# A wait of GpSimd for TensorE's sums by tile ahead of each step's gathers in a graph network's edge blocks

### Which function is being tuned?

```python
for s in range(2):
    ce = concat([e, n[senders], n[receivers]], axis=-1)      # 64 + 64 + 64 features
    e = e + ln(silu(ce @ w0[s] + b0[s]) @ w1[s] + b1[s])     # an edge block
    agg = segment_sum(e, receivers, num_segments=12500)      # sums by receiver
    n = n + ln(mlp(concat([n, agg])))                        # a node block
```

### Which lines change?

In the blocks with `expand` GpSimd waits, before the gathers of a step, until the counter of the sums by tile shows that the step four in front of it is done. `L_GA` is 2 there, so in GpSimd's round j the step is m = j - 2, and `done(eng, p_seg, j, 6)` waits for a count of j - 5 = m - 3, which steps 0 to m - 4 make. In the first rounds, where the count would not be positive, no wait is made.

```diff
                     def step(j, i, b):
                         if stage(j, L_GA):
                             k = (b - L_GA) % 8
                             done(eng, v_ix, j, L_GA)
+                            if expand:
+                                done(eng, p_seg, j, L_GA + 4)
                             settle(eng, s_m[1])
                             for s in range(G):
                                 eng.indirect_dma_start(out=gt[k][:, s, :], out_offset=None, in_=table[:, :],
```

### Where does the old version spend its time?

How to read it: one execution, slowest core, us unless ns; L and a number is a source line. 1 busy time by engine, 2 the same in 40 slices (tenths; PEclk the granted TensorE clock), 3 DMA queues, 4 the chain that set the end, 5 groups by cost and what they waited for, 6 DMA issues and landing times. The chain is left out here.

```text
span 17875.3 us, 250948 instructions
## 1 busy us (share of the span) xinstructions
PE 10872.5 (61%) x60291; PEld 8825.6 (49%) x60291; DVE 7867.0 (44%) x23814; ACT 2931.1 (16%) x5120; POOL 12960.2 (73%) x13511
## 2 busy tenths in 40 slices
PE   0677777777333333333367777777766677766775
PEld 0566666666333333333355555555544555555553
DVE  2544444444211111111165555555555555555554
ACT  0233333333000000000021111111112111111111
POOL 1677777777677777777667777777767777777775
PEclk5566666666555555555578888787877877787777
DMA  1222222222111111111145555555544444444442
GB/s 63 63 68 69 68 69 69 68 69 68 40 13 13 13 13 13 13 13 13 12 112 155 154 154 155 155 156 155 155 108 120 130 128 131 128 132 128 129 129 57
DMA packets 1972908, 1565.57 MB, mean 88 GB/s; under 512 B 1281651, under 2 KB 1438711, under 8 KB 1970983
## 3 DMA queue, kind: packets, MB, share of 16 engines
q10 hardware_dynamic: 932800, 898.88, 15.5%
q0 software_dynamic: 446304, 295.04, 10.5%
q1 hardware_dynamic: 593455, 368.48, 7.7%
HBM read 956.61 MB, written 604.22 MB: 87 GB/s over the span
## 5 line engine op out<-in xcount | busy, mean ns | idle before, releaser
L715 POOL DMA_INDIRECT s_gt<-ta_d,s_ix x6448 | 6233.1, 967 | 2053.2 <-issue 1963.2
L877 PE MATMUL psw<-g_R,g_P 128*128 128x80 f32 (+1 forms) x12896 | 2910.4, 398 | 3580.3 <-DVE g_R L759 2613.4
L877 PEld LDWEIGHTS psw<-g_R,g_P 128*128 128x128 f32 x12896 | 2802.8, 329 | 4033.8 <-issue 4033.8
L715 POOL DMA_INDIRECT g_gt<-xs_d,g_ix x3224 | 3061.0, 949 | 1022.6 <-issue 982.8
L715 POOL DMA_INDIRECT g_gt<-ys_d,g_ix x3224 | 3057.6, 948 | 995.9 <-issue 982.8
L759 DVE TENSOR_TENSOR g_R<-g_gt,ew 128x128 f32<-128x128 f32 x806 | 247.7, 307 | 5080.9 <-DMA g_gt<-ys_d,g_ix 3378.5
L877 PEld LDWEIGHTS psw<-s_R,s_P 128*128 128x128 f32 x12896 | 1698.1, 204 | 584.1 <-issue 564.0
L856 PE MATMUL ps<-ident,s_gt 128*128 128x128 f32 x3224 | 699.4, 356 | 2065.5 <-DMA s_gt<-ta_d,s_ix 2063.8
L877 PE MATMUL psw<-s_R,s_P 128*128 128x64 f32 x12896 | 1617.9, 281 | 21.5 <-issue 17.8
L856 PEld LDWEIGHTS ps<-ident,s_gt 128*128 128x128 f32 x3224 | 452.9, 177 | 2305.0 <-issue 1518.5
L862 PE MATMUL ps<-s_Pt,s_Bw 128*64 128x128 f32 x12896 | 1275.0, 361 | 16.8 <-DVE s_Pt L749 16.8
(11 more groups left out here) (309 smaller groups left out, 12607.6 us busy)
## 6 DMA issues: line engine op xcount, KB each, us to landing
s_dl<-dl_d SPq DMA_DIRECT2D x404, 512.0 KB
seg_d<-s_sg ACTq DMA_DIRECT2D x806, 256.0 KB
seg_d<-g_sg ACTq DMA_DIRECT2D x403, 320.0 KB
z_d<-g_rT ACTq DMA_DIRECT2D x403, 256.0 KB
s_z<-z_d ACTq DMA_DIRECT2D x403, 256.0 KB
s_gt<-ta_d,s_ix POOLq DMA_INDIRECT x6448
s_Bw<-tb_d ACTq DMA_DIRECT2D x3224, 32.0 KB
s_Bw<-tb_d SPq DMA_DIRECT2D x3224, 32.0 KB
```

The lines of the kernel that those rows point to most:

```text
L715: eng.indirect_dma_start(out=gt[k][:, s, :], out_offset=None, in_=table[:, :], in_offset=bass.IndirectOffsetOnAxis(ap=ix[k][:, s:s + 1], a ...
L877: last = eng.matmul(psw[:, SP_ * t:SP_ * t + FS], P[k][:, s, :], R[k][:, s, :], start=True, stop=True)
```

### How fast was the old version?

| what | before |
| --- | --- |
| time, median of 3 runs | 17,874.91 us (17,873.65 to 17,890.51) |
| profiled execution, time / span | 17,877.06 / 17,875.3 us |
| PE, PEld, DVE, ACT, POOL busy | 61%, 49%, 44%, 16%, 73% |
| first edge block, gathers from | 9,097.4 us |
| second edge block, gathers from | 13,477.9 us |
| POOL busy, 9,300 to 13,300 us | 2,996.55 of 4,000 us |
| PE busy, same stretch | 2,936.60 us, granted clock 0.80 |
| POOL busy, 13,800 to 17,800 us | 2,988.31 of 4,000 us |
| PE busy, same stretch | 2,736.80 us, granted clock 0.79 |

### Did it help?

The edit cost 2.2% of the run time.

| what | before | after |
| --- | --- | --- |
| median time | 17,883.06 us | 18,265.95 us |
| ratio, 95% interval | | 1.0216 (1.0205 to 1.0227) |
| span of the profiled execution | 17,875.3 us | 18,285.3 us |

The kernel is 2.2% slower, 383 us by the medians and 410 us by the two profiled spans. The times of before in this table come from the runs beside the changed kernel.

The account below looks back on a forecast made before the run. GpSimd's gathers were taken to set the pace of both edge blocks. Nothing is removed and binding waits add 25 us, so the forecast was no measurable change: 17,900 us, range 17,868 to 17,985.

Parts of the forecast that it names:

- GpSimd bounds both blocks, and time it loses is lost: Both edge blocks: 6448 gathers of 967 ns, eight to a 10.3 us step; time GpSimd loses to waiting is lost.
- A wait that is met stays hidden: Before a step's first gather: GpSimd shows at most 0.30 us there, so a further met wait should stay hidden.
- One step in eight binds, by 0.25 us, 25 us in all: Edge blocks: of 806 steps, one in eight was taken to wait for the sums, by 0.25 us: 25 us.
- three samples: Sums against gathers four steps later: 1.4 us to spare (183/187), 2.9 us (198/202), binding by about 0.3 us (196/200).
- The 1 to 3 us to spare: Edge blocks: sums ended 1.4 us (first) and 2.9 us (second) before the gathers four steps later began.
- The strongest way to the other side: Edge blocks: late rows or TensorE cost 403 steps 0.25 us each, 100 us, 17,975 us; slower by over 0.2%: 0.40.

### Why was the prediction wrong?

The main cause: GpSimd sets the pace of both edge blocks, and with the new wait it stands still until TensorE has made the sums of the step four in front. TensorE makes these behind its wait for the rows of the step two in front. Those rows land late in every second step, because SyncE's 512 KB load of the receivers' offsets runs beside them. In the profiled execution 295 of the 806 steps stood still so, and lost 359 us of the 410 us between the two spans.

- *GpSimd bounds both blocks, and time it loses is lost.* Right. Its busy time and its idle time before the gathers account for 408 of the 410 us.
- *A wait that is met stays hidden.* Right. With the same wait one step looser (five in front), the time is 1.000 of before (0.999 to 1.0009).
- *One step in eight binds, by 0.25 us, 25 us in all.* This is the step that failed, and the mis-sized term. About three steps in eight bind (295 of 806 pause before their first gather), and a pause costs 1.2 us in the mean. The term was taken from three samples, and the trace of before already held more. Over all its steps, 301 of 806 began less than 0.78 us after the sums that they would have to wait for. If the steps of that trace are held up accordingly, with every other duration left as it was, GpSimd loses 161 us in the first block and 102 in the second: 263 us, 18,140 us in all, outside the range that was given.
- *The 1 to 3 us to spare are all usable.* They are not. In the trace of after, no step that waited begins its gathers less than 0.77 us after the end of the sums, and the prediction set this release at zero. That was the larger part of the error in the term: with the release at zero the same reckoning over all steps gives 64 + 29 = 93 us, which would still have lain inside the range.
- *The strongest way to the other side: every second step loses 0.25 us.* The pattern was right and the size was not. In the first block 161 of the 162 pauses fall on odd steps, in the second all 133 on even ones.
- The rest, from 263 to 410 us, has three parts. Some 96 us are pauses beyond that reckoning (359 us against 263), 90 of them in the first block: what the wait did to itself. There the stretch from an odd step's last gather to the sums behind it grew from 10.3 to 10.75 us in the mean. Of these 0.45 us, 0.34 are rows that come later (3.9 us after the last gather before, 4.25 after), and 0.10 the part of TensorE's round from the transposes to the sums. The lower clock after TensorE's idling is hardly it: that part of the round ran at a mean granted clock of 0.68 before the change already, and at 0.67 after it. Why the rows come later is not shown. A further 40 us are gaps of up to 0.81 us between the first and the second gather of a step, at one place of the eight-step loop; no row shows what ends them. The last 12 us are gathers that take longer.

What shows the cause, and does not only argue it: with 15/16 of the receivers' offsets left unloaded and the wait kept, 47 us of loss remain, and with the load split into one half each step, all work kept, 86 us. Both bring the times from last gather to first transpose of odd and even steps within 0.5 us of each other, where they were 1.6 us apart. With the sums moved ahead of the transposes the second block went back from 4,264 to 4,123 us (before: 4,110) though the rows of its even steps still landed late. The first block got slower by that order, where TensorE came to wait for VectorE, and bears no witness.

The Trainium skill, Perfetto Trace Analysis, section "DMA Instruction — SWDGE (GPSIMD)", says that the recorded end of such an instruction is when the last descriptor has been generated, and not when the data has moved. This case's trace agrees: in the odd steps of the first block before, TensorE's first transpose came 3.9 us in the mean after the recorded end of the step's last gather, and in 192 of 200 of them TensorE had stood idle until the rows came.

### What carries over to other kernels?

Before a wait is put on the engine that sets the pace, work out the time to spare over all steps and not over a few, odd and even ones apart where a load comes once in two steps, and take off the time that the release itself needs. When a producer makes the awaited result behind a wait for the waiter's own output, the ring is closed. Here landing, transposes, sums and release had to fit into the 10.2 us of one step, and in the odd steps of the first block landing to sums alone took 10.3 us before the change. One step more of distance made the wait free. A large load that is made once in two steps set the worst step here; the same bytes in equal parts took away three quarters of the loss.

### What did the runs show of the hardware?

- From the modelled end of TensorE's sums to the start of the gather that waited for them, at least 0.77 us passed; 0.80 us in the rows shown.
- In the steps with early rows (even ones of the first block, odd ones of the second) the first transpose came, before the change, 2.3 and 2.0 us in the mean after the record of the last gather had ended, so the rows had landed by then. Beside a 512 KB load, two stores of 256 KB and twelve loads of 32 KB it came after 5.4 us.
- The second gather of a step came up to 0.81 us late, in one of eight unrolled steps. Here the first one waited (0.86 us of idle time) and the second began 1.11 us after the first had ended:

```profile
13880.00 0.94 POOL L717 DMA_INDIRECT s_gt<-ta_d,s_ix  x1 [0.86 <-PE psw L879]
13882.05 0.94 POOL L717 DMA_INDIRECT s_gt<-ta_d,s_ix  x1 [1.11 <-issue]
```

It does not appear where no step waits (before, and with the wait for five in front). But it is not tied to a pause of the same step: with 15/16 of the offsets' load left out, it came 47 times, and only 14 of these steps had paused. Its cause stays open.
